# Last batch: both halves of y ahead of the silus of batch 30, four up products in attention banks, one sum moved

**Profile.** One profiled execution on the slowest core, in us unless ns is written; L12 is line 12 of the kernel. 1 busy time (PEld: TensorE's weight loads), 2 busy tenths in 40 slices (PEclk: granted clock), 3 DMA queues, 4 the chain that ended last, 5 costly groups with the idle time before them and its releaser, 6 DMA issues.

```text
span 1000.3 us, 21178 instructions
## 1 busy us (share of the span) xinstructions
PE 894.4 (89%) x5376; PEld 520.5 (52%) x5376; DVE 847.7 (85%) x2222; ACT 653.4 (65%) x1141; POOL 394.0 (39%) x617
## 2 busy tenths in 40 slices
PE   0009999957999999999999999999999999999996
PEld 0009999933555555555555555555555555555542
DVE  7998999935888888888888888888888888888884
ACT  5716666645777667767777776676777776676752
POOL 1336666663333333333333333333333333333320
PEclk9999999978999999999999999999999999999999
DMA  1002222187343333334434444444433333333433
GB/s 37 0 11 59 67 64 63 52 100 132 85 106 105 105 105 105 105 105 115 115 106 117 123 116 115 114 112 113 113 105 105 105 105 105 105 105 105 112 99 105
DMA packets 237167, 95.52 MB, mean 95 GB/s; under 512 B 215392, under 2 KB 224992, under 8 KB 237152
## 3 DMA queue, kind: packets, MB, share of 16 engines
q1 hardware_dynamic: 227664, 92.20, 35.1%
q0 software_dynamic: 9488, 3.15, 2.9%
HBM read 15.09 MB, written 16.78 MB: 32 GB/s over the span
## 4 chain that ended last, share of the span: by engine, by line
PE 74%; DVE 1%; DMA 1%; issue 1%; ACT 0%; POOLq 0%; DVEq 0%; SPq 0%; ACTq 0%
PE bank L830 21%; PE bank L841 11%; PE bank L64 8%; PE bank L804 6%; PE bank L805 6%; PE bank L806 6%; PE bank L759 5%; PE bank L760 5%; PE bank L761 5%; PE bank L816 1%; DVE hidden L1046 0%; DMA hidden_t<-hidden 0%; DMA yt<-y 0%; DVE p_lo L1013 0%; DVE h_t L1058 0%
## 5 line engine op out<-in xcount | busy, mean ns | idle before, releaser
L830 PE MATMUL bank<-up,yt 128*128 128x512 bf16 x1024 | 236.7, 379 | 2.3 <-DMA yt<-y 1.5
L518 PE MATMUL mix<-p,q 128*128 128x128 f32 x512 | 103.5, 284 | 78.7 <-DVE q L475 78.7
L830 PEld LDWEIGHTS bank<-up,yt 128*128 128x128 f16 x1024 | 100.0, 98 | 109.5 <-DMA yt<-y 1.9
L699 POOL TENSOR_SCALAR scale<-moments 128x1 f32<-128x1 f32 x128 | 28.3, 221 | 323.8 <-DVE moments L987 323.4
L1046 DVE SCALAR_TENSOR_TENSOR hidden<-bank,gates,silu 128x128 bf16<-128x128 f32 x512 | 143.7, 344 | 9.6 <-ACT silu L896 9.5
L891 ACT ACTIVATE p_hi<-bank 128x512 f16<-128x512 f32 x128 | 69.6, 595 | 110.8 <-PE bank L64 110.7
L1000 DVE TENSOR_REDUCE neg_max<-bank 128x1 f32<-128x512 f32 x128 | 88.2, 689 | 48.3 <-PE bank L761 48.3
L841 PE MATMUL bank<-down,hidden_t 128*128 128x512 bf16 x512 | 121.5, 380 | 3.6 <-DMA hidden_t<-hidden 2.0
L518 PEld LDWEIGHTS mix<-p,q 128*128 128x128 f32 x512 | 79.0, 195 | 84.0 <-issue 83.9
L759 PE MATMUL bank<-x_hi 128*128 128x512 f16 x256 | 98.7, 386 | 9.4 <-POOL x_lo L713 7.4
L518 PE MATMUL mix<-p,q_part 128*128 128x128 f32 x512 | 100.4, 278 | 0.0
(11 more groups left out here) (147 smaller groups left out, 1760.8 us busy)
## 6 DMA issues: line engine op xcount, KB each, us to landing
out<-h_t SPq DMA_DIRECT2D x64, 256.0 KB, 2.1
h<-h_t SPq DMA_DIRECT2D x31, 512.0 KB, 3.2
c<-in_c SPq DMA_DIRECT2D x128, 64.0 KB, 2.2
up<-in_w POOLq DMA_DIRECT2D x16, 128.0 KB, 6.9
down<-in_w POOLq DMA_DIRECT2D x1, 1024.0 KB, 12.6
yt<-y SPq DMA_TRANSPOSE x64, 2.7
hidden_t<-hidden SPq DMA_TRANSPOSE x64, 2.7
xt_lo<-x_lo SPq DMA_TRANSPOSE x32, 2.8
```

Source lines behind the costliest of these rows:

```text
L518: last = nc.tensor.matmul(PS[2 * p + s][:, h * P:(h + 1) * P], W[term][s][:, h, :, :].rearrange("p a1 a0 -> p (a1 a0)"), W["p"][p][:, :, s ...
L830: last = mm(F[2 * half + w][:], W["yt"][:, c, 0, k, :], W["up"][:, k, half, w, :], start=(k == 0), stop=(k == LC - 1))
```

**Starting point.**

| what | value |
| --- | --- |
| median of 3 runs | 1002.13 us |
| the profiled execution: time, span | 1002.43 us, 1000.3 us |
| busy: TensorE, VectorE, ScalarE, GpSimd | 89%, 85%, 65%, 39% |
| granted TensorE clock, mean | 0.989 |
| silus of batch 30's half 1 (L896), ScalarE | start at 972.33 and 974.05, 0.60 each |
| sum of batch 29's half 1 (L1058), VectorE | starts at 974.00, 0.68 |
| four products of up for batch 31, half 1 (L830), 16 matmuls | start at 986.38, 3.61 |
| the two down products of batch 31 (L841), 8 matmuls each | start at 990.80 (1.89) and at 994.65 |
| last sum (L1058) | starts at 997.11, 0.69 |

**Reference program.**

```python
h = _L0_tok_ref(x, log_dt, log_w_real, w_imag, 512)    # 32 x 256 x 512
h = h + _L0_attn_ref(_layernorm(h, axis=-1))            # scores = x^T x, softmax, context
h = h + _L0_ffn_ref(_layernorm(h, axis=-1), router_w, w1, w2, w3)

# in _L0_ffn_ref, on the normed rows:
top_scores, selected = jax.lax.top_k(x_flat @ router_w.T, 2)
top_scores = softmax(top_scores)
h = silu(x1) * x3          # x1 = xb @ w1[e], x3 = xb @ w3[e], bfloat16
routed = h @ w2[e]
out = sum over the two experts of routed * top_score
```

**Change tried.** On batch 31 alone, ScalarE writes both halves of y before it takes the two silus of batch 30's half 1. The first group of up products of batch 31's half 1 goes to the attention banks A[0] and A[1], waits for the sums of the context in place of a gated product, and its silu waits for one gated product more. The sum of batch 30's half 1 is taken behind the last gated product of batch 31.

```diff
@@ -598,6 +598,10 @@
     def final(b):
         return isinstance(b, int) and b == B - 1
 
+    def up_bank(b, c, half, w):
+
+        return A[w] if final(b) and c == 1 and half == 0 else F[2 * half + w]
+
     def run(engine, step):
 
         def at(t):
@@ -823,11 +827,13 @@
                     if first(b):
                         pe.wait_ge(weights_here, DMA * (2 * E + 1))
                     pe.wait_ge(yt_here[c], DMA * b + DMA)
-                    if not (first(b) and c == 0):
+                    if final(b) and c == 1 and half == 0:
+                        pe.wait_ge(h2_ready, HC * b + HC)
+                    elif not (first(b) and c == 0):
                         pe.wait_ge(hidden_ready, 4 * b + 2 * c + half - 1)
                     for w in range(2):
                         for k in range(LC):
-                            last = mm(F[2 * half + w][:], W["yt"][:, c, 0, k, :], W["up"][:, k, half, w, :],
+                            last = mm(up_bank(b, c, half, w)[:], W["yt"][:, c, 0, k, :], W["up"][:, k, half, w, :],
                                       start=(k == 0), stop=(k == LC - 1))
                     last.then_inc(up_ready, 1)
 
@@ -893,7 +899,9 @@
 
                 def silu(b, c, half):
                     act.wait_ge(up_ready, 4 * b + 2 * c + half + 1)
-                    S.activation(W["silu"][:, half, :], F[2 * half][:], ACT.Silu).then_inc(silu_ready, 1)
+                    if final(b) and c == 1 and half == 0:
+                        act.wait_ge(hidden_ready, 4 * b + 1)
+                    S.activation(W["silu"][:, half, :], up_bank(b, c, half, 0)[:], ACT.Silu).then_inc(silu_ready, 1)
 
                 def keep_h(b, c):
                     act.wait_ge(moments_ready[0], HC * b + c + 1)
@@ -956,14 +964,19 @@
                     whole(0, a, 1)
                 if t is not None:
                     high(1, t, 0)
+                if final(t):
+                    whole(1, t, 0)
+                    high(1, t, 1)
+                    whole(1, t, 1)
                 if u is not None:
                     silu(u, 1, 0)
-                if t is not None:
+                if t is not None and not final(t):
                     whole(1, t, 0)
                 if u is not None:
                     silu(u, 1, 1)
                 if t is not None:
                     warm_exp()
+                if t is not None and not final(t):
                     high(1, t, 1)
                     whole(1, t, 1)
                 if a is not None:
@@ -1044,7 +1057,7 @@
                     dve.wait_ge(silu_ready, 4 * b + 2 * c + half + 1)
                     for e in range(HALF):
                         last = V.scalar_tensor_tensor(
-                            out=W["hidden"][:, c, half * HALF + e, :], in0=F[2 * half + 1][:, e * P:(e + 1) * P],
+                            out=W["hidden"][:, c, half * HALF + e, :], in0=up_bank(b, c, half, 1)[:, e * P:(e + 1) * P],
                             scalar=W["gates"][:, c, half * HALF + e:half * HALF + e + 1],
                             in1=W["silu"][:, half, e * P:(e + 1) * P], op0=ALU.mult, op1=ALU.mult)
                     last.then_inc(hidden_ready, 1)
@@ -1091,12 +1104,14 @@
                     y_moments(t, 1)
                 if u is not None:
                     gated(u, 1, 0)
-                if v is not None:
+                if v is not None and not final(u):
                     result(v, 1)
                 if a is not None:
                     row_max(a, 1)
                 if u is not None:
                     gated(u, 1, 1)
+                if v is not None and final(u):
+                    result(v, 1)
                 if a is not None:
                     row_max(a, 0)
                     row_max(a, 2)
```

**Outcome.** Change in run time: +0.41%.

The kernel became slower: median 1006.37 us (1005.0 to 1007.22, five runs) against 1002.13 us (1000.99 to 1002.66), a ratio of 1.0041 with a 95% interval of 1.0028 to 1.0053. The profiled execution took 1005.0 us, its span is 1002.8 us.

The account below looks back on a forecast made before the run. One dependent chain of batch 31 sets the end in the last 30 us; +2.0 us at the last down product, +0.3 and -0.5 for the clock, sum about +2: 1004.2 us, range 1002.9 to 1005.8.

Parts of the forecast that it names:

- the step the forecast named: On ScalarE, both silus of batch 30 wait behind y of batch 31; the router and gates come 1.7 us later.
- The moved sum: Batch 30's sum behind the last gated product, to 993.4, its store (about 0.35) first; last transposition leaves near 993.85, not 991.88.
- The queue term: In SyncE's queue, the late gated product's transposition (1.23) goes ahead of y's second half: y near 980.6 instead of 978.90.
- The up products in the attention banks: They no longer wait for the first gated product and start only some 0.7 later than before, giving part back.
- The clock term: TensorE idles from 974.0 to about 978.2, its clock may fall (+0.3); the last down product may run faster (-0.5).

**Why the prediction was right about the direction and too small.**

The forecast was 1004.2 us, 2 more than before, with a range of 1002.9 to 1005.8. Measured were 4.24 more (by the interval of the ratio 2.8 to 5.3), outside the range. The steps below are counted in us from the end of GpSimd's shift for y's second half; from there to the end of the last sum, the tail, it was 23.61 us before and 28.16 after in the profiled executions.

**The main cause was the step the forecast named.** Writing both halves of y in front of the silus of batch 30 made the router late. With that order alone, in the kernel before, the time was 1005.3 us against 1002.46 (1.0029, 1.0019 to 1.0039); with that order alone taken out of the change it was 1002.56 against 1002.46 (0.9997, 0.9987 to 1.0007). The moved sum adds to it: with that sum alone put back in its old place the kernel took 1003.81 us against 1002.46 (1.0013, 1.0003 to 1.0023). So without the early y nothing is lost, and with it the moved sum, with whatever the clock adds behind it, makes 2.9 of the 4.24 us by these medians. Two terms of the forecast failed: the delay in the queue, and the clock.

**The queue term was too small: the second transposition of y came 2.70 us late, not the 1.7 forecast.** The forecast counted, in SyncE's queue, the transposition of batch 30's late hidden half, and left out what stands in front of that: the store of batch 29's sum, which waits for the same late silus, and behind it the transposition of y's first half. That first half started 976.72 - 972.21 = 4.51 us behind the shift instead of 975.41 - 974.19 = 1.22. With the store alone put behind both transpositions of y, the second one started 0.93 us earlier, 6.48 us behind the shift, near the 6.4 that the forecast's own queue gives (980.6 - 974.19), and the last gated product ended 0.84 us earlier. The forecast saw the same queue hold the last transposition by the store of batch 30, and did not look for its twin one step earlier.

**The up products in the attention banks** were forecast to give part back, and did: by 0.7 us (the start of the last down product, 22.47 us behind the shift with them and y first, 23.17 with y first alone).

**The moved sum** was forecast to add about 1 us between the last gated product and the last down product. It added 1.05: with y first, the sum in its old place and full clock, 22.47 - 19.60 = 2.87 us lie between the two; with the sum moved, and the clock kept full by 16 matmuls that nobody reads in TensorE's last two waits, 23.53 - 19.61 = 3.92.

**The clock term had the wrong sign in the profiled execution.** The forecast took +0.3 for a fall in TensorE's idle time near 974 to 978 and -0.5 for a last down product at full clock. The first fall came: the down product of batch 30 took 3.36 us at a granted clock of 0.54 in its window. It cost nothing in this execution, since the router then waited 0.64 us for y. But TensorE also waited 2.53 us for the moved sum, the clock fell in the down product behind it (2.66 us in the chain of waits), and the last one ran at 0.50 (3.59 us in that chain against 2.43 before). That is 0.33 us at the start of the last down product (23.86 against 23.53 with those 16 matmuls) and 3.59 - 2.43 = 1.16 in it, together 1.5 of the tail, where the forecast had -0.2.

The parts in the profiled executions are 2.71 (y first) - 0.70 (banks) + 1.06 (sum, 23.53 against 22.47) + 0.33 + 1.16 (clock) = 4.56 of the tail's 4.55. This agreement proves nothing by itself: each part is the step from one kernel's start of the last down product to the next one's, so they add up whatever their causes are, and each start is read from one execution.

By the times, the clock's part stays open. With the 16 matmuls the median was 1004.84 us against 1006.37, but the intervals of the two ratios overlap. The mean granted clock of the change's five executions was 0.985 in two, the profiled one among them, and 0.990 in three; with the 16 matmuls it was 0.988 to 0.990 in all ten. So the low clock at the end was probably not in every execution; and the three at 0.990, 1005.59, 1006.87 and 1007.22 us, were not the shorter ones: the two at 0.985 took 1005.0 and 1006.37. With the order on ScalarE taken back, the profiled execution had low clock in both last down products, and the median still equals that of before.

The Trainium skill, page "TensorE: Matmul & The Clock Gate", section "What's actually happening", says that the array has two states, 1.2 and 2.4 GHz. The trace agrees: the last down product stood at 0.50 throughout, and at 1.00 in the kernel with those 16 matmuls. A value between, such as the 0.69 of the down product in front of it, is that of a window in which the level changed: its first weight loads came about 0.2 us apart, the last two 0.42.

**What to carry to other kernels.**

Before moving work to the front of an in-order engine, follow what it pushes back to every queue that waits on it: here two silus held a sum, that sum a store, and the store, in one DMA queue, a transposition that had nothing to do with them. Read such a queue backwards from the transfer you want early, over all entries in front of it, and ask of each which engine it waits for. An added wait of TensorE costs more than its length if the clock falls behind it; matmuls that nobody reads can keep the clock up where they fit into the wait, as 16 of them did at the end of this kernel in the execution that was profiled. Whether that gains time is for the medians to say, and here they leave it open.

**What the runs showed of the hardware.**

After the change the clock fell within the eight matmuls behind a wait of 2.53 us, and eight more, behind a further 0.88 us of idle time, all ran at half clock, 0.43 us apart instead of 0.22. With the waits filled, the same products took 1.9 us. The same 2.5 us of wait did not always do it: with the store of batch 29 put later in SyncE's queue, TensorE waited 2.54 us at the same place, and both down products ran at 1.00 (1.89 and 1.90 us). Behind a longer wait it fell each time: in all six kernels with y first, TensorE waited 4.18 to 4.20 us for the sum of batch 29, and the eight matmuls behind it took 2.58 to 3.55 us; in the two with y in its old place it waited 0.81 there, and they took 1.89. The Trainium skill, page "TensorE: Matmul & The Clock Gate", section "Wait — 56ns, not 53.3ns?", gives 426.7 ns from start to start for 512 columns at the low level; the 0.43 us of the trace agree.

With both the store of batch 29 and the transposition of batch 30's hidden half put behind y in SyncE's queue, the second transposition of y started 4.45 us earlier (7.41 to 2.96) but the logits came only 0.84 earlier (10.58 to 9.74), as much as with the store alone moved. The next limit stood just behind: the down product that waits for batch 29's late sum, and the low clock in it and in the up products behind it (0.70 and 0.66 in their windows).
